# One sequence of layer 0 moved between the items of layer 1, and weighted rows summed in pairs

## The edit

Layer 0's attention for the fourth sequence (48 items) is taken out of steps -1 to 54, over which the other ticks are now spread, and run as "late" items, one in every second step from step 59. A late item goes through one bank in turn: scores, transposed probabilities and the head's output all use bank 1. Its query, key and value tiles have buffers of their own. Since bank 1 held the second part of layer 1's scores, these now go through bank 0 in two parts of 512 and 234 columns, the second once ScalarE has copied the first, with two copies in place of one. Each late tile is finished (divided, projected, added, its norm taken) between the items as well. The sum of the weighted rows takes two rows side by side, 256 columns a product, in all tiles and not only in the first seven; the two halves of the bank are then added to the tile by two adds. VectorE masks the late item after the third of an item's five passes. The loads of W1 and W2 and of the query slots are put in the new order.

```diff
-            return 2 if g <= TPB else 1
+            return 2
 
         O_W = 2 * ROWS
+        LATE = 1
...
-        xn_3 = S(3100, TPB * C, ROWS).rearrange("p (i c) -> p i c", i=TPB)
+        xn_3 = S(3125, TPB * C, ROWS).rearrange("p (i c) -> p i c", i=TPB)
+
+        late_p, late_pt, late_tok = S(4625, KEYS0_PAD, ROWS), S(768, KEYS0_PAD, ROWS), S(1268, C, ROWS)
+
+        def queries0(b):
+            return qk_late[:, 0:T_PAD] if b == B - 1 else QK[:, b % 2, 0, :]
+
+        def keys0(b):
+            return qk_late[:, T_PAD:T_PAD + KEYS0_PAD] if b == B - 1 else QK[:, b % 2, 1, :]
+
+        def values0(b):
+            return v_late[:, :, :, :] if b == B - 1 else v_b[:, b % 2, :, 0:4, :]
 
...
-        ITEMS0 = TILES * B
+        ITEMS0 = TILES * (B - 1)
...
+        LATE_AT = 59
+        LATE_ITEM = dict(scores=0, mask=1, exp=1, turn=1, move=2, values=2, copy=2)
+        LATE_TILE = dict(turn=0, divide=1, back=1, move=2, out=2, add=3, root=4, rooted=5)
+
+        def late_item(k, stage):
+            i, odd = divmod(k - LATE_ITEM[stage] - LATE_AT, 2)
+            return [i] if not odd and 0 <= i < TILES else []
+
+        def late_tile(k, stage):
+            i, rest = divmod(k - LATE_TILE[stage] - LATE_AT - 2 * H, 2 * H)
+            return [NT - TPB + i] if rest == 0 and 0 <= i < TPB else []
...
-                    w = ROWS * chunks0[s % TPB]
-                    pe.matmul(s0_bank[n % 2][0:ROWS, 0:w], lhsT, KT[:, 0:w], start=True, stop=True).then_inc(s_ready, 1)
-                else:
+                return q_slot[slot][:, ROWS * h:ROWS * (h + 1)]
+
+            def scores0(n):
+                tile, w = n // H, ROWS * chunks0[n // H % TPB]
+                lhsT = query(tile % Q_SLOTS, n % H)
+                pe.matmul(s0_bank[n % 2][0:ROWS, 0:w], lhsT, keys0(tile // TPB)[:, 0:w],
+                          start=True, stop=True).then_inc(s_ready, 1)
+
+            def scores1_part(n, part):
+
+                tile = n // H
+                KT = QK[:, tile // TPB % 2, 1, :]
+                if part == 0:
+                    lhsT = query(tile % 2, n % H)
                     pe.wait_ge(s_free, 1)
                     pe.sem_inc(s_free, -1)
-                    at_bank = s1_banks(n)
-                    pe.matmul(bank[at_bank][0:ROWS, :], lhsT, KT[:, 0:512], start=True, stop=True)
-                    pe.matmul(bank[at_bank + 1][0:ROWS, 0:T_REAL - 512], lhsT, KT[:, 512:T_REAL],
-                              start=True, stop=True).then_inc(s_ready, 1)
+                    pe.matmul(bank[s1_banks(n)][0:ROWS, :], lhsT, KT[:, 0:512], start=True, stop=True).then_inc(s_ready, 1)
+                    return
+                lhsT = q_slot[tile % 2][:, ROWS * (n % H):ROWS * (n % H + 1)]
+                if not alone(n):
+                    pe.wait_ge(s_half, 1)
+                    pe.sem_inc(s_half, -1)
+                pe.matmul(bank[s1_banks(n) + alone(n)][0:ROWS, 0:T_REAL - 512], lhsT, KT[:, 512:T_REAL],
+                          start=True, stop=True).then_inc(s_ready, 1)
+
+            def scores1(n):
+                scores1_part(n, 0)
+                scores1_part(n, 1)
...
+            def late_scores(k):
+                for n in late_item(k, "scores"):
+                    w = ROWS * chunks0[n // H]
+                    lhsT = query(2, n % H)
+                    pe.wait_ge(late_free, 1)
+                    pe.sem_inc(late_free, -1)
+                    pe.matmul(bank[LATE][0:ROWS, 0:w], lhsT, keys0(B - 1)[:, 0:w], start=True, stop=True).then_inc(late_s, 1)
+
+            def late_turn(k):
+                for n in late_item(k, "turn"):
+                    pe.wait_ge(late_p_ready, 1)
+                    pe.sem_inc(late_p_ready, -1)
+                    for c in range(chunks0[n // H]):
+                        ins = pe.transpose(bank[LATE][0:ROWS, ROWS * c:ROWS * (c + 1)],
+                                           late_p[:, ROWS * c:ROWS * (c + 1)], ident[0:ROWS, 0:ROWS])
+                    ins.then_inc(late_t, 1)
+
+            def late_values(k):
+                for n in late_item(k, "values"):
+                    h, last = n % H, chunks0[n // H] - 1
+                    row = QUAD * (h % 4)
+                    pe.wait_ge(late_pt_ready, 1)
+                    pe.sem_inc(late_pt_ready, -1)
+                    for c in range(last + 1):
+                        ins = pe.matmul(bank[LATE][row:row + VW, 0:ROWS], v_late[:, h, c, :],
+                                        late_pt[:, ROWS * c:ROWS * (c + 1)], start=(c == 0), stop=(c == last))
+                    ins.then_inc(late_o, 1)
+
+            def late_finish(k):
+                for _ in late_tile(k, "turn"):
+                    finish_turn(BANK_X, 1)
+                for _ in late_tile(k, "back"):
+                    finish_back(BANK_X, 1)
+                for _ in late_tile(k, "out"):
+                    finish_out(0, BANK_X, 1)
 
 
...
-            def slot1(n):
-                return NT + n // H
-
-            def tick1(n):
-                if n + 1 <= D_ITEMS:
-                    scores(1, slot1(n + 1), n + 1)
+            def tick1(n, k):
+                split = n + 1 < D_ITEMS
+                if split:
+                    scores1_part(n + 1, 0)
+                elif n + 1 == D_ITEMS:
+                    scores1(n + 1)
                 elif n == D_ITEMS:
                     pe.wait_ge(usum_free, 1)
                     take(BANK_Y)
-                    scores(1, slot1(n + 1), n + 1)
+                    scores1(n + 1)
                 if D_ITEMS <= n and n + 2 < ITEMS1:
-                    scores(1, slot1(n + 2), n + 2)
+                    scores1(n + 2)
                 if 1 <= n <= ITEMS1:
                     transposes(1, n - 1, n == 1)
+                late_values(k)
+                if split:
+                    scores1_part(n + 1, 1)
                 if 2 <= n <= ITEMS1 + 1:
-                    values(1, slot1(n - 2), n - 2, n - 2 == ITEMS1 - 1)
+                    values(1, n - 2, n - 2 == ITEMS1 - 1)
 
             def tick1_end(n, bk):
                 for _ in at1(n, "turn"):
@@ -718,20 +813,23 @@
                         sums_piece(k)
                 if n >= -1:
                     if n == -1:
-                        scores(1, slot1(0), 0)
+                        scores1(0)
                     else:
-                        tick1(n)
+                        tick1(n, k)
                 if not early:
                     sums_piece(k)
                 project_piece(k)
                 if n >= 0:
+                    late_turn(k)
+                    late_finish(k)
                     tick1_end(n, BANK_Y)
                     prepare(n, BANK_Y)
                 rank_piece(k)
+                late_scores(k)
...
+            def copy_part_scores(n, part):
+                begin, end = ((0, 512), (512, T_REAL))[part]
                 act.wait_ge(s_ready, 1)
                 act.sem_inc(s_ready, -1)
...
+                act.copy(s1[n % 2][:, begin:end], bank[0][0:ROWS, 0:end - begin]).then_inc((s_half, s_here)[part], 1)
...
+            def late_move(k):
+                for n in late_item(k, "move"):
+                    w = ROWS * chunks0[n // H]
+                    act.wait_ge(late_t, 1)
+                    act.sem_inc(late_t, -1)
+                    act.copy(late_pt[:, 0:w], bank[LATE][0:ROWS, 0:w]).then_inc(late_pt_ready, 1)
+
+            def late_rest(k):
+                for n in late_item(k, "exp"):
+                    w = ROWS * chunks0[n // H]
+                    act.wait_ge(late_masked, 1)
+                    act.sem_inc(late_masked, -1)
+                    act.activation(late_p[:, 0:w], late_p[:, 0:w], ACT.Exp,
+                                   bias=negmax[:, 3:4], scale=-1.0).then_inc(late_p_ready, 1)
+                for n in late_item(k, "copy"):
+                    h = n % H
+                    row = QUAD * (h % 4)
+                    act.wait_ge(late_o, 1)
+                    act.sem_inc(late_o, -1)
+                    ins = act.copy(o_late[row:row + VW, h // 4, :], bank[LATE][row:row + VW, 0:ROWS])
+                    if h == H - 1:
+                        both(ins, late_free, osb_ready[LATE])
+                    else:
+                        ins.then_inc(late_free, 1)
...
+                    for _ in late_tile(k, "move"):
+                        finish_back(BANK_X, 1)
+                    for tile in late_tile(k, "root"):
+                        root(tile, tile + 1)
+                    late_move(k)
+                if n + 1 == D_ITEMS:
                     copy_scores(n + 1)
+                elif n >= -1:
+                    copy_part_scores(n + 1, 0)
                 if n >= 1:
                     move(1, n - 1)
+                if -1 <= n < D_ITEMS - 1:
+                    copy_part_scores(n + 1, 1)
+                late_rest(k)
...
+            def late_mask(k):
+                for n in late_item(k, "mask"):
+                    i = n // H
```

(149 more changed lines are left out.)

6 lines of the change are left out of this document (1 added, 5 removed).

## The program it belongs to

```python
h = tok(x)                                   # convolution, relu, batch norm
h = h + L0_attn(layernorm(h))                # causal softmax attention, some key columns masked
h = h + L0_ffn(layernorm(h))                 # "memory": product keys, 8 heads x top 8 of 128 x 128 rows
#   x = gelu(q_tok . w_down[indices]);  out = sum_k (x * softmax(best_s))_k * w_up[indices]_k
h = h + L1_attn(layernorm(h))                # attention over the 16 largest of 746 scores
h = h + L1_ffn(layernorm(h))                 # 8 experts of 512, two gates
```

## The kernel as it stood

| | |
|---|---|
| median of 3 runs | 2997.84 us (2993.95 to 3003.12) |
| the profiled execution's own time | 2991.97 us |
| its span in the trace | 2990.2 us |
| TensorE busy, weight loads busy | 76%, 53% |
| VectorE, ScalarE, GpSimd busy | 71%, 51%, 61% |
| first and last gather start at | 129.9 and 2311.9 us |
| first and last exponential of layer 0 | 67.6 and 857.2 us |
| first copy of layer 1's scores | 916.5 us |

### Its profile

One profiled execution on the slowest core, in us unless ns is written; L12 is line 12 of the kernel. 1 busy time (PEld: TensorE's weight loads), 2 busy tenths in 40 slices (PEclk: granted clock), 3 DMA queues, 4 the chain that ended last, 5 costly groups with the idle time before them and its releaser, 6 DMA issues. The chain is left out here.

```text
span 2990.2 us, 45320 instructions
## 1 busy us (share of the span) xinstructions
PE 2261.9 (76%) x11680; PEld 1578.8 (53%) x11680; DVE 2115.4 (71%) x8366; ACT 1533.7 (51%) x3268; POOL 1825.6 (61%) x1780
## 2 busy tenths in 40 slices
PE   4677787788867767766776676767766788889998
PEld 3445555555545556554555455555555566544444
DVE  3344545435567888887989888798886788866776
ACT  2333544445544545554555445555444466666665
POOL 0263555447667777777777777777777023346776
PEclk7788888788987888877888888888888899999999
DMA  3131222223333333333333333333333010000000
GB/s 67 28 89 50 78 78 78 68 62 99 93 92 95 105 103 104 103 101 102 104 102 103 102 103 102 104 102 104 104 101 101 3 59 3 1 1 4 7 4 7
DMA packets 91892, 217.84 MB, mean 73 GB/s; under 512 B 37664, under 2 KB 40891, under 8 KB 91397
## 3 DMA queue, kind: packets, MB, share of 16 engines
q0 software_dynamic: 73728, 201.42, 23.5%
q1 hardware_dynamic: 17503, 13.49, 1.9%
q10 hardware_dynamic: 422, 0.16, 0.0%
HBM read 210.35 MB, written 1.53 MB: 71 GB/s over the span
## 5 line engine op out<-in xcount | busy, mean ns | idle before, releaser
L1650 POOL DMA_INDIRECT arena<-in_tables,idx x1536 | 1508.6, 982 | 803.8 <-issue 453.9
L481 PE MATMUL psum<-att,v_b 125*17 125x125 f32 x3392 | 469.5, 287 | 64.5 <-PEq L477 64.5
L451 PE MATMUL psum<-QK,q_slot 128*125 128x512 f32 x384 | 265.2, 779 | 280.4 <-PEq L449 280.3
L940 ACT ACTIVATE arena<-arena,vals 125x128 f32<-125x128 f32 x1536 | 465.7, 391 | 10.8 <-ACTq L936 6.5
L1372 DVE CUSTOM_DVE_ANT_0 arena<-arena,xn 125x128 f32<-125x128 f32 x1536 | 340.8, 288 | 85.0 <-DMA arena<-in_tables,idx 81.6
L481 PEld LDWEIGHTS psum<-att,v_b 125*17 125x17 f32 x3392 | 316.3, 102 | 160.1 <-issue 88.0
L598 PE MATMUL psum<-arena,ident 125*125 125x128 f32 (+1 forms) x2624 | 375.9, 302 | 6.0 <-PEq L595 5.8
L834 ACT ACTIVATE att<-att,negmax 125x746 f32<-125x746 f32 x144 | 131.7, 915 | 462.6 <-ACTq L833 462.3
L598 PEld LDWEIGHTS psum<-arena,ident 125*125 125x125 f32 x2624 | 339.0, 193 | 43.8 <-issue 26.5
L1143 DVE CUSTOM_DVE_ANT_0 att<-psum,stage 125x375 f32<-125x375 f32 (+3 forms) x192 | 100.8, 526 | 349.1 <-DVEq L1140 343.6
L466 PE MATMUL psum<-ident,att 125*125 125x125 f32 x1696 | 300.0, 311 | 57.1 <-PEq L460 56.1
(11 more groups left out here) (170 smaller groups left out, 3392.1 us busy)
## 6 DMA issues: line engine op xcount, KB each, us to landing
arena<-in_tables,idx POOLq DMA_INDIRECT x1536
q_slot<-QK SPq DMA_DIRECT2D x384, 7.8 KB
arena<-in_W SPq DMA_DIRECT2D x2, 2048.0 KB, 10.3
arena<-in_x SPq DMA_DIRECT2D x5, 186.5 KB
stage<-in_mask SPq DMA_DIRECT2D x1, 793.5 KB
pkwq<-in_pkwq SPq DMA_DIRECT2D x1, 512.0 KB, 13.6
pkkeys<-in_pkkeys SPq DMA_DIRECT2D x1, 512.0 KB, 14.0
out<-h_tok SPq DMA_DIRECT2D x2, 250.0 KB
```

The costliest lines, as they stand in the source:

```text
L451: pe.matmul(bank[at_bank][0:ROWS, :], lhsT, KT[:, 0:512], start=True, stop=True)
L481: ins = pe.matmul(bank[BANK_O][row:row + VW, column:column + ROWS], v_b[:, par, h, c, :], pt[n % 2][:, ROWS * c:ROWS * (c + 1)], start=(c ...
L940: ins = act.activation(up, up, ACT.Copy, scale=vals[:, k:k + 1])
L1650: pool.indirect_dma_start(out=G[:, c, r, :], out_offset=None, in_=t["tables"], in_offset=bass.IndirectOffsetOnAxis(ap=idx[p][:, k:k + 1], ...
```

## Expected

GpSimd's gathers were taken to pace the kernel when running freely, and TensorE's work to hold them up beside layer 0. Sum: 2998 - 125 (layer 0 stretch) + 15 (late items) = 2888 us, range 2845 to 2950.

## On the chip

New time over old: 0.9751, so faster.

The changed kernel takes 2923.91 us (median of 4 runs, 2917.41 to 2930.17) against 2998.27 us for the one before (median of 4 runs, 2993.95 to 3003.12): ratio 0.9751, 95% interval 0.972 to 0.9783, so 74 us or 2.5% faster. The profiled execution after took 2917.41 us with a span of 2915.5 us.

The account below looks back on a forecast made before the run.

Parts of the forecast that it names:

- The gathers' pace as the frame of the sum: After the first tiles, GpSimd's gathers pace the kernel when running freely: 770 in 1000 us, 1.30 us each.
- 125 us gained in the layer 0 stretch: Between 228 and 850 us: removing 48 items frees 108 us of TensorE, about 133 us at 81% occupancy, counted as 125.
- The price of an item, 2.3 us of TensorE: Layer 0 item: one 0.57 us score product, on average 17/6 transposes of 0.31 us and as many 0.29 us value products.
- The ceiling of 145 us: Between 228 and 850 us: most recoverable of GpSimd's 200.2 us chunk waits, as the ring's 55.2 us first filling mostly stays.
- 15 us given back by the late items: Between layer 1's items: VectorE's added work fits into waits; 15 us charged for late handovers and scores in two parts.
- Nothing for the paired sums: Sums of weighted rows: pairing spares TensorE time where it isn't the limit, counted as zero.
- The end unchanged: End of the kernel, the last 48 items alone and the experts: no change in time.
- The other side, 150 to 200 us lost by late handovers in every step: VectorE's chain held up 1.5 us a step over 96 to 145 steps, kernel about 3050 us; chance of slower 0.06.

## Review

### Why the prediction was right, and which of its terms were not

The forecast was 2888 us, 110 us faster, in a range of 2845 to 2950 us; the time is 2923.91 us, 74 us faster.

**The main cause.** Moving 48 of layer 0's 192 attention items out of the stretch in which GpSimd's gathers were held back for want of free ring chunks (quarters of the ring that takes the gathered rows). In the traces the gathers' waits for chunks there fell from 206.7 to 101.7 us, and layer 1's first item began at 805.6 instead of 916.5 us, 110.9 us earlier. With the move alone and the sums as before, the kernel took 2922.48 us, as fast as with both halves of the change; with the paired sums alone it took 3001.69 us against 2996.64 us, a loss of 0.2%.

**The gathers' pace as the frame of the sum: right.** After the layer 0 stretch GpSimd gathers once in 1.30 us before (770 in 1000 us) and once in 1.32 us after (1045 in 1380 us), and the six kernels measured that have no late items need 1395 to 1398 us from layer 1's first item to the last gather. Only time that gathers had waited for could be won, and that is what was won. Of the Trainium skill, DMA: Bandwidth & Descriptors, section SWDGE vs HWDGE vs iDMA, says that for such transfers a core of GpSimd computes the descriptors in software; the trace agrees in so far as GpSimd is busy 0.98 us with each gather and issues the next only after it.

**125 us gained in the layer 0 stretch: 111 us measured, but the reasoning failed.** The prediction took 108 us of TensorE work and divided by TensorE's 81% occupancy, as if TensorE set the pace. With one transpose and one value product left in each of the 192 items, an estimated 160 us of TensorE work less at mean prices, the stretch became only 32.7 us shorter. TensorE's busy time over the same 352 gathers fell by only 54 us, from 503.6 to 449.9 us. One part of the reason is the clock: in the stretch from 228 to 800 us, which then had fewer products, the mean granted clock fell from 0.85 to 0.78 between its levels of 1.2 and 2.4 GHz, and untouched 500-column products went from 666 to 740 ns. The Trainium skill, TensorE: Matmul & The Clock Gate, section What's actually happening, says that the default state is throttled and that activity releases the throttle; the runs agree with it in the direction, fewer products, lower clock. The other part is that an item is a ring: scores, mask, exponential, transposes, copy and values on three engines, which run them in the program's order with the memory layer's pieces in between. With VectorE's and ScalarE's passes of all items cut to one chunk instead, with TensorE's work intact, the stretch became 49.5 us shorter, although these two engines are busy less than half of it. Taking 48 items out whole, with all their turns, is worth 110.9 / 48 = 2.3 us an item. How the 2.3 us divide between first chunks, scores, handovers and clock was not measured and stays open.

**The price of an item, 2.3 us of TensorE: right, by luck.** It was added up from the mean durations of single records. A score product leaves two records in the trace, and the prediction took one of them, 0.57 us; by busy time it costs 185.1 / 192 = 0.96 us. A transpose and a value product were taken at 0.31 and 0.29 us, but their records overlap, and by busy time they cost 300.0 / 1696 = 0.18 and 469.5 / 1696 = 0.28 us. The two errors cancel: by busy time an item is 2.25 us. That 2.3 us of time were gained for each doesn't show that TensorE sets the pace, as the cut of its chunks gave so much less.

**The ceiling of 145 us: right as a bound, wrong in its parts.** The 55.2 us wait of the ring's first filling was to stay for the most part and became 17.7 us, as the first sum of rows came 36 us earlier. On the other side the steps were to run close to the gathers' pace, and 83.1 us of waits for chunks remain between 260 and 840 us.

**15 us given back by the late items: 27 us measured.** The stretch from layer 1's first item to the last gather grew from 1395.4 to 1422.0 us. With the late items (the moved ones) and their finishing left out it took 1397.5 us, so they are the price, and layer 1's scores in two parts through one bank are as good as free without them. The kernel without late items took 2904.82 us, 19 us less than the changed one. Too small was the 15 us, charged for handovers and the split scores on the ground that VectorE's added work, an estimated 35 us, would fit into its 64.9 us of waits for gathers. These waits did shrink, to 37.0 us, and were gone from 1240 to 1900 us. But their total isn't a budget that can be spent anywhere. The third sequence is projected from 1780 to 1900 us while late items still run, and there GpSimd now waited 17.6 us for chunks; in the kernel before that projection lies some 90 us later, and from 1860 to 2110 us VectorE had no wait for gathers at all to give up. The late items' handovers show as well: VectorE stood 15.4 us before late masks, TensorE 17.6 us before late value products. How the 27 us divide between such handovers and the added work was not measured.

**Nothing for the paired sums: right** within 0.2%, the 5 us that they lost alone.

**The end unchanged: off by up to 10 us.** From the last gather on the changed kernel takes 687.9 us, before 678.3 us. The five kernels without the move show 676.7 to 685.4 us there, while the three with it show 687.9 to 689.4 us, one profiled execution of each. So some 7 us seem to belong to the move even when the late items are left out. What causes it was not tried.

**The other side, 150 to 200 us lost by late handovers in every step, did not come**: a late item with its handovers, its work and its share of the finishing costs 0.5 us (24.5 us over 48).

### What to carry to other kernels

Find first the stretch in which the engine that bounds the whole program stands waiting, and move work out of it to where that engine hardly waits; here 105 us of 207 us of waits vanished, for 27 us of new cost. Price such work by whole items and not by the busiest engine's share of them, since in a ring of three engines no one engine's busy time need be the pace: here cuts on TensorE and cuts on the other two both gained, and TensorE gave back a part of its own by a lower clock. Before counting on slack at the new place, look at it in pieces as short as the work to be put in: 64.9 us of waits over 1350 us hid a stretch of 250 us in which there was none, and the added work stood in part of it.

### What the runs showed of the hardware

- Taking work from TensorE can cost clock: with one transpose and one value product left in each item of layer 0, records went from 2172 to 1551 in the stretch from 228 to 800 us and the granted clock from 0.85 to 0.78; 256-column products that were left alone went from 425 to 460 ns in the mean (228 to 780 us).
- With less work for VectorE and ScalarE, and so more TensorE records in the same stretch (2370), the granted clock rose to 0.88. It rose to 0.88 from 0.84 in the 1380 us of layer 1's items too, where the late items raised TensorE's busy time from 967 to 1047 us.
- A 256-column product against the identity took 379 ns and a 128-column one 273 ns (medians), so two rows side by side spare 167 ns of two single ones; where GpSimd waited only 11.3 us for the sums, the kernel didn't get faster.
- An fp32 value product stands in the trace as two records (3392 for 1696 value products) that overlap: eight records of this group, whose mean is 287 ns, took 1.03 us. Busy time of the group over products is the mean price of one, and the mean duration times the count is not. Nor is it the price of one left alone: with one value product an item instead of up to four, one took 0.46 us of busy time instead of 0.30 us, in part perhaps by the lower clock.
